# Single loads of expert numbers, another order of the last sums, and a quarter in the last level of an inverse

## The edit

TensorE's stream loads the first two expert numbers ahead of the blocks, and one more behind each block's expansion. VectorE does the inner rows of the shared groups 4 to 7 one group earlier against the sums; GpSimd splits the rows of group 6 ahead of the first routed sum, and those of group 7 ahead of the third; the rows of group 7 are loaded into a buffer of their own (`h3last`), ahead of the products. In the last level of the inverse, only the quarter with rows 0 to 63 and columns 64 to 111 of `triT` is computed and written.

```diff
+UPPER, LOWER = slice(0, 64), slice(64, 112)
...
         additions = [("shared", g) for g in range(FRONT)]
-        for n in range(G - FRONT):
-            additions += ([("shared", FRONT + n - 1)] if n > 0 else []) + [("routed", 2 * n), ("routed", 2 * n + 1)]
-        additions += [("shared", G - 1)]
+        additions += [("shared", 4), ("routed", 0), ("shared", 5), ("routed", 1), ("routed", 2), ("routed", 3)]
+        additions += [("shared", 6), ("routed", 4), ("routed", 5), ("routed", 6), ("shared", 7), ("routed", 7)]
...
             def load_turned(g):
                 sp.wait_ge(s3["sent"], 16 * (GB * (g + 1) + 1))
-                if g >= 2:
+                if 2 <= g < G - 1:
                     sp.wait_ge(s["u_ps"], FC * G + DC * (g - 1))
                 if g >= 1:
                     sp.wait_ge(s3["ht_in"], 16 * DC * g)
-                to = h3lo[g % 2][:].bitcast(F32).rearrange("p c (j t) -> p c j t", j=GB)
+                raw = h3last[:] if g == G - 1 else h3lo[g % 2][:].bitcast(F32)
+                to = raw.rearrange("p c (j t) -> p c j t", j=GB)
...
             load_turned(6)
+            load_turned(7)
             for n in range(RINGS):
                 sp.wait_ge(s4[f"out{n}"], ring_turn(NBLK - 1 - (NBLK - 1 - n) % RINGS))
             for g in range(RINGS):
                 load_products(g)
-            load_turned(7)
...
+            low_shared(6)
             add_products(0)
-            low_shared(6)
             add_products(1)
-            add_products(2)
             low_shared(7)
-            for g in range(3, G):
+            for g in range(2, G):
                 add_products(g)
...
                     for j in (2 * u, 2 * u + 1):
-                        mm = pe.matmul(bank[6 + u][0:T, cols(j % 2)], cT[:, n, j], tri[:, j], start=True, stop=True)
+                        if n < len(LEVELS) - 1:
+                            mm = pe.matmul(bank[6 + u][0:T, cols(j % 2)], cT[:, n, j], tri[:, j], start=True, stop=True)
+                        else:
+                            mm = pe.matmul(bank[6 + u][LOWER, cols(j % 2)][:, UPPER], cT[:, n, j, LOWER], tri[:, j, UPPER], start=True, stop=True)
...
-                        mm = pe.matmul(bank[2 + u][0:T, cols(j % 2)], xq[:, j], triT[:, j], start=True, stop=True)
+                        if n < len(LEVELS) - 1:
+                            mm = pe.matmul(bank[2 + u][0:T, cols(j % 2)], xq[:, j], triT[:, j], start=True, stop=True)
+                        else:
+                            mm = pe.matmul(bank[2 + u][UPPER, cols(j % 2)][:, LOWER], xq[:, j, UPPER], triT[:, j, LOWER], start=True, stop=True)
...
-            def owners_of(first):
-                many = owner_i[0:1, first:min(first + OWNERS, NBLK)]
+            def owners_of(first, n):
+                many = owner_i[0:1, first:min(first + n, NBLK)]
                 return nc.values_load_multi_w_load_instructions(many, engines=[mybir.EngineType.PE], min_val=0, max_val=NE - 1)[1]
...
-                owners = list(owners_of(0))
+                owners = list(owners_of(0, 2))
                 transpose_block(0)
                 transpose_block(1)
                 for i in range(NBLK):
                     expand_block(i, owners[i])
+                    if i + 2 < NBLK:
+                        owners += owners_of(i + 2, 1)
                     if i > 0:
                         transpose_hidden(i - 1)
                     if i + 2 < NBLK:
                         transpose_block(i + 2)
                     if i > 1:
                         contract_block(i - 2, owners[i - 2])
-                    if i % OWNERS == OWNERS // 2 and len(owners) < NBLK:
-                        owners += owners_of(len(owners))
...
-                        nc.scalar.copy(xq[:, 2 * u:2 * u + 2], bank[6 + u][0:T, 0:2 * T]).then_inc(s["xsb"], 1)
+                        if n < len(LEVELS) - 1:
+                            nc.scalar.copy(xq[:, 2 * u:2 * u + 2], bank[6 + u][0:T, 0:2 * T]).then_inc(s["xsb"], 1)
+                        else:
+                            quarter = bank[6 + u][LOWER, 0:2 * T].rearrange("s (j t) -> s j t", j=2)[:, :, UPPER]
+                            nc.scalar.copy(xq[LOWER, 2 * u:2 * u + 2, UPPER], quarter).then_inc(s["xsb"], 1)
...
-                        nc.vector.tensor_tensor(triT[:, rows], triT[:, rows], bank[2 + u][0:T, 0:2 * T].rearrange("s (j t) -> s j t", j=2), op=ALU.add).then_inc(s["triT_up"], 1)
+                        if n < NL - 1:
+                            nc.vector.tensor_tensor(triT[:, rows], triT[:, rows], bank[2 + u][0:T, 0:2 * T].rearrange("s (j t) -> s j t", j=2), op=ALU.add).then_inc(s["triT_up"], 1)
+                        else:
+                            quarter = bank[2 + u][UPPER, 0:2 * T].rearrange("s (j t) -> s j t", j=2)[:, :, LOWER]
+                            nc.vector.tensor_copy(triT[UPPER, rows, LOWER], quarter).then_inc(s["triT_up"], 1)
...
-            for n, g in enumerate(range(FRONT, G)):
-                shared(g)
-                if n > 0:
-                    add_shared(g - 1)
-                add_routed(2 * n)
-                add_routed(2 * n + 1)
-            add_shared(G - 1)
+            shared(4)
+            shared(5)
+            add_shared(4)
+            add_routed(0)
+            shared(6)
+            add_shared(5)
+            for g in (1, 2, 3):
+                add_routed(g)
+            shared(7)
+            add_shared(6)
+            for g in (4, 5, 6):
+                add_routed(g)
+            add_shared(7)
+            add_routed(7)
```

More of the change, by code:

```diff
@@ L288, in decoder_layer @@
             start = w3("start", [P, AHEAD])
-            w3("gap", [P, GAP3])
+            h3last = w3("h3last", [P, DC, GT])
+            w3("gap", [P, GAP3 - DC * GT])
             e2 = [w3(f"e2_{part}", [P, NE, DC, D], F32R) for part in ("hi", "lo")]
@@ L763, in low_shared @@
                 pool.wait_ge(s["ht_hi"], G + g + 1)
-                nc.gpsimd.tensor_tensor(h3lo[g % 2][:], h3lo[g % 2][:].bitcast(F32), h3hi[g % 2][:].bitcast(F32), op=ALU.subtract).then_inc(s["ht_lo"], 1)
+                raw = h3last[:] if g == G - 1 else h3lo[g % 2][:].bitcast(F32)
+                nc.gpsimd.tensor_tensor(h3lo[g % 2][:], raw, h3hi[g % 2][:].bitcast(F32), op=ALU.subtract).then_inc(s["ht_lo"], 1)
             def step(t, par, masks=True, power=True):
@@ L1654, in high_shared @@
                 act.wait_ge(s3["ht_in"], 16 * DC * (g + 1))
-                nc.scalar.copy(h3hi[g % 2][:], h3lo[g % 2][:].bitcast(F32)).then_inc(s["ht_hi"], 1)
+                if g == G - 1:
+                    act.wait_ge(s["u_ps"], FC * G + DC * (g - 1))
+                raw = h3last[:] if g == G - 1 else h3lo[g % 2][:].bitcast(F32)
+                nc.scalar.copy(h3hi[g % 2][:], raw).then_inc(s["ht_hi"], 1)
             def high_expert(k):
```

## What the kernel has to compute

```python
x = x + attn(layernorm(x))             # delta rule: S += b (v - S k) k^T, o = S q; then a gated MLP
x = x + xattn(layernorm(x), ctx, mask) # 16 heads, 375 keys in each row
x = x + ffn(layernorm(x))

def ffn(x):                            # 6 experts, the two best of each token, and a shared expert
    probs = sigmoid(x @ gate_w.T + gate_b)
    w, idx = top_k(probs, 2);  w = w / (sum(w) + 1e-8)
    y = sum over e of ge[:, e] * ((silu(x @ ew1[e].T) * (x @ ew3[e].T)) @ ew2[e].T)
    z = (silu(x @ fc1.T) * (x @ fc2.T)) @ fc3.T
    return y + z
```

## Baseline

| | |
|---|---|
| median of 3 runs | 1406.23 us (1405.17 to 1407.32) |
| profiled execution: own time, span | 1402.75 us, 1400.7 us |
| mean granted TensorE clock | 0.965 of full speed |
| busy: TensorE, VectorE, ScalarE, GpSimd | 92%, 65%, 47%, 37% |
| chain that ended last: TensorE, issue | 52%, 4% |
| copies of the inverse's `xq` (L1552) | 96, mean 348 ns |

### Its profile

How to read it: one execution, slowest core, us unless ns; L and a number is a source line. 1 busy time by engine, 2 the same in 40 slices (tenths; PEclk the granted TensorE clock), 3 DMA queues, 4 the chain that set the end, 5 groups by cost and what they waited for, 6 DMA issues and landing times.

```text
span 1400.7 us, 34502 instructions
## 1 busy us (share of the span) xinstructions
PE 1283.3 (92%) x11122; PEld 1161.5 (83%) x11122; DVE 911.5 (65%) x2932; ACT 653.2 (47%) x1524; POOL 512.4 (37%) x709
## 2 busy tenths in 40 slices
PE   5899999999988889999999999999999878988966
PEld 4889988989977778989989998998998667877856
DVE  4685585575665567777777777777777564544546
ACT  3544334343333255555555555555555634544521
POOL 3232231242232333344444444443443622332344
PEclk9999999999989899999999999999999988999987
DMA  8599400000000354555555555455563432322367
GB/s 195 129 232 240 110 0 0 0 0 0 0 21 25 81 140 117 149 143 132 127 144 131 141 139 139 128 136 131 142 152 89 111 107 65 96 81 84 101 165 201
DMA packets 131262, 151.39 MB, mean 108 GB/s; under 512 B 41107, under 2 KB 111108, under 8 KB 131156
## 3 DMA queue, kind: packets, MB, share of 16 engines
q1 hardware_dynamic: 124436, 134.55, 39.5%
q0 software_dynamic: 6160, 15.69, 3.3%
q10 hardware_dynamic: 576, 0.07, 0.0%
HBM read 79.27 MB, written 45.82 MB: 89 GB/s over the span
## 4 chain that ended last, share of the span: by engine, by line
PE 52%; issue 4%; DVE 3%; POOL 2%; DMA 1%; ACT 1%; SPq 1%; DVEq 0%; POOLq 0%; ACTq 0%
PE psum L871 9%; PE psum L1113 8%; PE psum L1147 6%; PE psum L1282 6%; PE psum L1133 5%; PE psum L1128 5%; PE psum L1302 3%; PE psum L1175 2%; PE psum L1083 2%; PE psum L1194 1%; PE psum L1161 1%; PE psum L1273 1%; PE psum L1290 1%; SPq L578 1%; PE psum L1340 1%
## 5 line engine op out<-in xcount | busy, mean ns | idle before, releaser
L2154 DVE CUSTOM_DVE_ANT_0 junk<-psum,biasq 112x375 f32<-112x375 f32 x512 | 270.2, 543 | 114.5 <-issue 94.9
L1631 ACT ACTIVATE pr<-psum 125x448 f32<-125x448 f32 x384 | 205.8, 546 | 80.2 <-PE psum L1133 73.4
L1133 PE MATMUL psum<-qst,kst 97*125 97x224 f32 x768 | 223.3, 351 | 0.0
L1113 PE MATMUL psum<-kst,qst 96*112 96x376 f32 x512 | 182.0, 371 | 5.7 <-DVE smax L2154 5.1
L1133 PEld LDWEIGHTS psum<-qst,kst 97*125 97x125 f32 x768 | 145.3, 189 | 6.7
L1128 PE MATMUL psum<-flagk,negbig 125*125 125x448 bf16 x384 | 138.1, 360 | 0.0
L713 POOL TENSOR_TENSOR rs<-rs,neg_half 112x1 f32<-112x1 f32 x32 | 18.2, 570 | 285.4 <-DVE rs L2067 285.4
L836 POOL DMA_INDIRECT routed_y<-yb,yrow x61 | 58.7, 963 | 150.8 <-ACT yb L1805 145.1
L1113 PEld LDWEIGHTS psum<-kst,qst 96*112 96x112 f32 x512 | 88.4, 177 | 28.8 <-DVE smax L2154 24.7
L1147 PE MATMUL psum<-pr,vaug 125*32 125x112 f32 x3072 | 94.8, 263 | 0.1
L1147 PEld LDWEIGHTS psum<-pr,vaug 125*32 125x32 f32 x3072 | 70.8, 110 | 16.0 <-issue 10.9
(11 more groups left out here) (311 smaller groups left out, 3533.9 us busy)
## 6 DMA issues: line engine op xcount, KB each, us to landing
kst<-khi SPq DMA_DIRECT2D x64, 376.0 KB, 4.4
routed_h<-in_route_pad SPq DMA_DIRECT2D x6, 3640.0 KB
kst<-klo SPq DMA_DIRECT2D x32, 376.0 KB, 6.1
ctxT<-in_ctxT SPq DMA_DIRECT2D x32, 375.0 KB, 3.5
hblk<-routed_h SPq DMA_DIRECT2D x61, 130.0 KB, 2.1
qst<-qhi SPq DMA_DIRECT2D x128, 56.0 KB, 2.2
stage<-in_e SPq DMA_DIRECT2D x21, 256.0 KB, 3.3
maskq<-in_mask SPq DMA_DIRECT2D x32, 164.1 KB
```

The lines of the kernel that those rows point to most:

```text
L1113: pe.matmul(bank[max_bank(n, hd)][0:T, 0:S2E], head(qst[par][0:ROWS], hd), pair(kst[par][0:ROWS], hd // 2), start=True, stop=True).then_in ...
L1133: mm = pe.matmul(bank[q % 3][0:KP, cols(i, 2 * T)], pair(kst[par], n)[:, cols(q // HPB, KP)], both(qst[par], n), start=False, stop=True, s ...
L1631: nc.scalar.activation(pr[q % PROBS][:].rearrange("k i q -> k (i q)"), bank[q % 3][0:KP, 0:GT], ACT.Exp, scale=1.0 / HD ** 0.5).then_inc(s ...
L2154: nc.vector.tensor_tensor_reduce(out=junk[:, hd % 2, :], in0=bank[max_bank(n, hd)][0:T, 0:S2], in1=biasq[:, par, :], scale=1.0, scalar=-3e ...
```

## Forecast, written ahead of the run

TensorE was taken to bound the routed blocks, and loads and output to be near the queues' limit at the end. 1406.2 - 23 (routed blocks) - 5 (end) - 1 (inverse), about 1377 us; stated 1378, between 1368 and 1391.

## On the chip

Run time went down by 2.5%.

The changed kernel takes 1369.98 us (median of 8 runs, 1369.12 to 1373.73), the kernel before 1406.54 us (median of 8 runs). The ratio is 0.9751, with a 95% interval of 0.9737 to 0.9765: about 35 us less. The profiled executions differ by 31.5 us, since the one of before (1402.75 us) lies among its shorter runs and that of the changed kernel (1371.30 us) among its longer ones.

The account below looks back on a forecast made before the run.

Parts of the forecast that it names:

- The idle time of 14.7 us before three expansions: Routed blocks: TensorE idles while its own instruction stream fetches expert numbers in batches; all 14.7 us would go.
- The slow blocks behind the pauses: Routed blocks: after each of three pauses the first block runs slowly, 2.92 us for six products instead of 1.41; 7 us lost.
- A single load: Routed blocks: fetching one expert number would take 0.4 us, some 0.6 us with its register work; 59 such loads.
- what is not hidden: Routed blocks: single loads should mostly be hidden; 2 us in all were allowed against the saving.
- The reading that a load lies behind work already handed over: Routed blocks: each single load lies behind a 1.4 us expansion already handed to TensorE, so should mostly be hidden.
- The register work: Routed blocks: after each batch load of expert numbers, 146 ns of register work for every number.
- The start of the blocks: Before the routed blocks' first transposes: TensorE idles 3.2 us fetching expert numbers; 3 us saved.
- The end stretch: Last groups' shared products no longer wait behind routed sums; product loads start some 3 us later, so only 5 us saved.
- The quarter in the inverse: Last level of the inverse: two copies or sums and their matmuls shorten by roughly 0.1 us each in eight groups; 1 us.
- the sum for the routed blocks: Routed blocks: 14.7 + 3 + 7 - 2, about 23 us less.

## Looking back

### Why the prediction was right, and where its sizes were off

1378 us was forecast, within 1368 to 1391; 1370 was measured. A routed block begins with its expansion, six products by the weights of its expert; the steps below are from one expansion to the next. The main cause is the one that was forecast: the batch loads of expert numbers held up TensorE's instruction stream, and the engine ran dry. With the single loads alone the kernel took 1380.2 us beside 1404.5 (ratio 0.9819, interval 0.9799 to 0.9840), some 25 us of the 35; with everything else of the change and the batch loads put back it took 1395.6 us, some 10 us less than before. The two add up to the whole.

1. The idle time of 14.7 us before three expansions would go: right. It is gone with the single loads and stands at 14.7 us again with the batch loads put back.

2. The slow blocks behind the pauses would cost 7 us: right in size. The steps between expansions give 22.4 us for the three pauses, so 7.7 beyond the idle time. The granted clock over the routed blocks was 0.94 before and is 1.00 after, and the same six products took 2.92 us behind the first and the third pause, at a granted clock of 0.50, and 1.40 elsewhere. With TensorE kept busy through most of the fetch, so that only 1.05 us of idle time were left, the clock stayed at 1.00 and the next blocks came at 2.65 and 2.55 us instead of 4.85 and 3.14; behind an idle time of 1.96 us it was 0.62 and the block was slow again. The Trainium skill, TensorE: Matmul & The Clock Gate, What's actually happening, says that the clock is throttled by default and that activity releases the throttle; the rows agree, since 2.92 us is about twice 1.40, as 2.4 GHz is twice 1.2.

3. A single load would take 0.6 us with its register work, and 2 us in all were allowed for what is not hidden: the first is right (0.30 us for the load, and the register work ends 0.6 to 0.7 us behind its start), the second was one of the terms that were off. Nothing sticks out: blocks follow at 2.54 us with 59 loads among them, as they did without. The reading that a load lies behind work already handed over was tested by loading eight numbers at a time: a fetch of some 2.9 us then left 0.7 to 1.3 us of idle time at each of six places (1377.0 us, 7 more), the granted clock stayed at 1.00, and a last fetch of five numbers, 2.0 us, left none. The Trainium skill, DMA: Bandwidth & Descriptors, Latency and other measured facts, gives `tensor_load` a floor of about 600 ns, which the compiler amortizes by unrolling four times; the runs show 0.30 us for one number, and here fewer at a time were better. The Trainium skill, Advanced Engine Details and Errata, Sequencer Loop, says that a control instruction runs in the sequencer while engine instructions can be queued. The trace agrees for what was handed over before: with matmuls added ahead of a batch load, TensorE worked on for 4 us behind the load's start, but nothing that stands behind the fetch came before its register work had ended.

4. The register work was read as 146 ns a number. By the trace before, each number of a batch took 0.28 us with the gaps between its steps ((1183.9 - 1179.7)/15), so that a batch of 16 took 5.8 to 5.9 us. This changed no term, since the idle time was taken from the waits.

5. The start of the blocks was put at 3 us: it was 4.3, since the first three blocks had run slowly too (a granted clock of 0.50 from 1153.8 to 1158.0 us before).

6. The end stretch was put at 5 us, a saving cut short because the products' loads start 3 us later and the loads seemed to be the bound. The size is right: with the old order the stretch from the last expansion took 65.1 to 67.9 us in four kernels, with the new one 60.8 to 61.9 in three. With the new order TensorE still waits 7.5 us there for the split of the last rows, where it had waited 12.7 for the inner rows of group 5. The reason for its smallness is neither shown nor refuted. For it speaks that in the changed kernel the DMA engines were busy for 98% of the time from 1320 to 1343 us and that the chain that ended last runs 20.55 us through a load of products. With the last rows loaded behind the products again, the products started 3.4 us earlier, and yet the kernel took 1378.0 us, 8 more: the rows were taken up some 15 us later, and GpSimd, which splits them between two sums, stood still for 8.3 us. So an earlier start of the products does not pay where it makes the rows late; what it would bring otherwise is open.

7. The quarter in the inverse was put at 1 us, from roughly 0.1 us for each copy or sum; alone it measured 2.5 us less (interval 0.4 to 4.5). The copies fell from 0.35 to 0.26 us and the sums from 0.39 to 0.25. The first group is 0.7 us shorter by the medians; how much the quarter gains in the other groups is open.

So the step that missed most is the sum for the routed blocks: 14.7 + 3 + 7 - 2, about 23 us, where the traces show 14.7 + 4.3 + 7.7 + 1.6, about 28 (the 1.6 are one block whose rows landed late before), and the timed run with the single loads alone 25. Nothing had to be subtracted for the single loads, and the start was worth more. The 8 us by which the kernel came out below the forecast come mostly from these and from the quarter, all off to the same side: the two timed parts are 25 and 10 us, where the forecast had 23 and 6.

### What to carry to other kernels

Here the instruction streams of TensorE and SyncE issued nothing else while they loaded numbers into registers; what counted was the length of one fetch against the work handed to the engine ahead of it. Small loads, each behind a long piece of work and some steps ahead of their use, cost nothing here, while batches cost their excess and, where the engine ran dry for some microseconds, slow blocks behind it. Before putting a large load first because it seems to bound, look whether a small one that in-order engines wait for would queue behind it.

### What the runs showed of the hardware that was not expected

A load of one number into TensorE's registers took 0.30 us, of 8 numbers 0.60, of 16 numbers up to 1.32; the loop that follows took 0.28 us a number, so it is the larger part of a batch. In these blocks TensorE's granted clock was 1.00 behind idle times of 0.66 to 1.48 us (eight numbers in a load, waits for rows, the third fetch with added matmuls); behind idle times of 1.92 and 1.96 us it was 0.61 and 0.62 over the next block, and behind those of 4.4 to 5.6 us it was 0.50 to 0.56 over the next 3 to 4 us. The second half of a load of 0.4 MB landed 17.4 us after its issue behind four loads of 0.9 MB each; issued ahead of them, it was taken up without a wait 4.2 us after its issue.
